# Reordered loads, normalisation on DVE, and weighed heads drained by ACT in a four-layer cross-attention kernel

### What is the reference?

```python
# layer 0 (H=16 heads of 16)
h = layer_norm(x, ln1_w, ln1_b)
q = h @ q_w + q_b;  k = ctx @ k_w + k_b;  v = ctx @ v_w + v_b
x = x + softmax(mask(q k^T / 4)) v @ cproj_w + cproj_b
x = x + gelu_tanh(layer_norm(x, ln2_w, ln2_b) @ fc_w + fc_b) @ proj_w + proj_b
# layer 1 (H=16 of 16): queries from ctx, keys and values from [ctx, x], rmsnorm, MLP of 1024
# layer 2: two cross-attentions with 16 heads of 128, then an MLP of 1024 (exact gelu)
# layer 3: masked self-attention, cross-attention to ctx (16 heads of 16 each), MLP of 1024
```

### What does the change do?

The transfers at the start are issued in another order and in smaller pieces: context before x, the key, value, query and output weights of layer 0 each with a signal of its own, the rows of biases in two pieces, the second mask later and into other memory. The key masks are made in two steps at two places. `xn` moves from GpSimd to DVE in both outer stages. `heads` moves from DVE to ACT in both outer stages. Both order strings are new, in the sequence of steps and in the PSUM banks; the first lines of each are shown.

```diff
-        self.raw["v"], self.raw["o"] = sb("raw v", [P, C, 2 * HK]), sb("raw o", [P, 2, D])
+        raw_vo = sb("raw vo", [P, 2 * C * 2 * HK])
+        self.raw["v"] = raw_vo[:, 0:C * 2 * HK].rearrange("p (c n) -> p c n", c=C)
+        self.raw["o"] = raw_vo[:, C * 2 * HK:].rearrange("p (h n) -> p h n", h=2)
...
-        self.m1_raw = self.A.tiles[1][:, :].bitcast(mybir.dt.int32)
+        self.m1_raw = raw_vo[:, :].bitcast(mybir.dt.int32)
...
-    stats L0 in 0 0, xn L0 in 0 0, stats L0 in 0 1, xn L0 in 0 1, ctx 0 5, stats L0 in 3 0, ctx 1 4, turn_in L0 in 0 0, stats L0 in 1 0, k L0 0 0 2,
-    stats L0 in 3 1, xn L0 in 1 0, xn L0 in 3 0, stats L0 in 2 0, stats L0 in 1 1, xn L0 in 1 1, stats L0 in 2 1, q L0 0 3, ctx 2 7, scores 0,
...
+    ctx 0 7, stats L0 in 0 0, stats L0 in 0 1, xn L0 in 0 0, xn L0 in 0 1, turn_in L0 in 0 7, stats L0 in 1 0, k L0 0 0 1, stats L0 in 1 1,
+    stats L0 in 2 0, residual L0 attn 0, q L0 0 0, stats L0 in 3 0, ctx 1 4, ctx 3 7, residual L0 attn 2, xn L0 in 1 0, xn L0 in 1 1, scores 0, minima 0,
...
-    stats M2 mlp 0 0, xn M2 mlp 0 0, stats M2 mlp 0 1, xn M2 mlp 0 1, stats M2 mlp 1 0, turn_in M2 mlp 0 0, stats M2 mlp 2 0, residual M2 mlp 2,
...
+    stats M2 mlp 0 0, stats M2 mlp 0 1, residual M2 mlp 0, xn M2 mlp 0 0, xn M2 mlp 0 1, stats M2 mlp 2 0, turn_in M2 mlp 0 5, residual M2 mlp 2,
...
+            if st == "A":
+                once("w_o0_loaded" if ly.name == "L0" else "w_one_loaded", 16)
...
+        def normalise(name, of, k, b):
+            event = (name, of, k, b)
+            rstd = part.rstd[k][:, b:b + 1]
+            dve.wait_ge(s["rstd_made"].sem, s["rstd_made"].at(event))
+            if (name, of) == ("L1", "mlp"):
+                i = dve.tensor_scalar(part.xn[k][:, b, :], part.xb[k][:, b, :], rstd, None, ALU.mult)
+            else:
+                i = dve.tensor_scalar(part.xn[k][:, b, :], m.x(k)[:, b, :], part.mv[k][:, b, 0:1], rstd, ALU.subtract, ALU.mult)
+            i.then_inc(s["xn_made"].sem, s["xn_made"].mark(event))
...
-        def heads(n):
-            ly, k, b, _ = units[n]
-            dve.wait_ge(s["weighed"].sem, s["weighed"].at((st, n)))
-            for c in range(C):
-                i = affine(part.OT[b][:, c, :], bank(6)[:, c * P:(c + 1) * P], None, ly.bv[:, c:c + 1])
-            i.then_inc(s["heads_drained"].sem, s["heads_drained"].mark((ly.name, k, b)))
...
-            elif what == "weigh" and units[a[0]][2:] in ENDS:
-                heads(*a)
...
-    def key_masks():
-        dve.wait_ge(s["key_masks_loaded"].sem, 32)
-        dve.tensor_scalar(m.m0[:, :, :].rearrange("p b s -> p (b s)"), m.m0_raw, 0.0, BIG, ALU.is_equal, ALU.mult)
+    def key_mask():
+        dve.wait_ge(s["mask0_loaded"].sem, 16)
+        dve.tensor_scalar(m.m0[:, :, :].rearrange("p b s -> p (b s)"), m.m0_raw, 0.0, BIG, ALU.is_equal, ALU.mult).then_inc(
+            s["mask0_made"].sem, s["mask0_made"].mark("mask"))
+        dve.wait_ge(s["mask0_made"].sem, s["mask0_made"].at("mask"))
+
+    def context_mask():
+        dve.wait_ge(s["mask1_loaded"].sem, 16)
         dve.tensor_scalar(m.m1[:, :, 0, :], m.m1_raw.rearrange("p (b s) -> p b s", b=B), 0.0, BIG, ALU.is_equal, ALU.mult).then_inc(
-            s["key_masks_made"].sem, s["key_masks_made"].mark("masks"))
-        dve.wait_ge(s["key_masks_made"].sem, s["key_masks_made"].at("masks"))
+            s["mask1_made"].sem, s["mask1_made"].mark("mask"))
+        dve.wait_ge(s["mask1_made"].sem, s["mask1_made"].at("mask"))
         dve.wait_ge(s["m1_cleared"].sem, 1)
...
+        def heads(n):
+            ly, k, b, _ = units[n]
+            act.wait_ge(s["weighed"].sem, s["weighed"].at((st, n)))
+            for c in range(C):
+                i = affine(part.OT[b][:, c, :], bank(6)[:, c * P:(c + 1) * P], None, ly.bv[:, c:c + 1])
+            i.then_inc(s["heads_drained"].sem, s["heads_drained"].mark((ly.name, k, b)))
...
-        def normalise(name, of, k, b):
-            event = (name, of, k, b)
-            rstd = part.rstd[k][:, b:b + 1]
-            pool.wait_ge(s["rstd_made"].sem, s["rstd_made"].at(event))
-            if (name, of) == ("L1", "mlp"):
-                i = pool.tensor_scalar(part.xn[k][:, b, :], part.xb[k][:, b, :], rstd, None, ALU.mult)
-            else:
-                i = pool.tensor_scalar(part.xn[k][:, b, :], m.x(k)[:, b, :], part.mv[k][:, b, 0:1], rstd, ALU.subtract, ALU.mult)
...
             if of == "mlp" and name == "L1":
                 pool.wait_ge(s["xn_made"].sem, s["xn_made"].at((name, of, k, SB - 1)))
             elif of == "mlp" and name != "M2":
-                pool.wait_ge(s["out_added"].sem, s["out_added"].at((name, k, SB - 1)))
+                for b in range(SB):
+                    pool.wait_ge(s["out_added"].sem, s["out_added"].at((name, k, b)))
             elif name == "L0":
-                pool.wait_ge(s["rows_loaded"].sem, 16)
+                pool.wait_ge(s["rows0_loaded"].sem, 16)
                 pool.wait_ge(s[f"x_loaded{k}"].sem, 16)
             elif name == "L3c":
-                pool.wait_ge(s["out_added"].sem, s["out_added"].at(("L3s", k, SB - 1)))
+                for b in range(SB):
+                    pool.wait_ge(s["out_added"].sem, s["out_added"].at(("L3s", k, b)))
             elif of == "attn":
                 pool.wait_ge(s["down_added"].sem, s["down_added"].at(("L0" if name == "L1" else "M2", k, SB - 1)))
+            if (name, of) == ("L1", "attn"):
+                pool.wait_ge(s["rows1_loaded"].sem, 16)
...
-    load_tokens(0)
-    load_weights("w_attn0_loaded", 0, 4)
-    for k in range(1, NS):
-        load_tokens(k)
-    sp.dma_start(m.m0_raw, ins["mask_bf1"].partition_broadcast(P)).then_inc(s["key_masks_loaded"].sem, s["key_masks_loaded"].mark(0, 16))
-    sp.dma_start(m.m1_raw, ins["mask_ik0"].partition_broadcast(P)).then_inc(s["key_masks_loaded"].sem, s["key_masks_loaded"].mark(1, 16))
-    sp.dma_start(m.rows[:, :, :].rearrange("p a b -> p (a b)"), ins["rows"].partition_broadcast(P)).then_inc(
-        s["rows_loaded"].sem, s["rows_loaded"].mark("rows", 16))
+    def load_rows(signal, first, until):
+        sp.dma_start(m.rows[:, first:until, :].rearrange("p a b -> p (a b)"), ins["rows"][first * D:until * D].partition_broadcast(P)).then_inc(
+            s[signal].sem, s[signal].mark("rows", 16))
+
+    load_ctx(0)
+    load_x(0)
+    load_weights("w_k0_loaded", 1, 2)
+    load_weights("w_v0_loaded", 2, 3)
+    load_weights("w_q0_loaded", 0, 1)
+    load_ctx(1)
+    load_x(1)
+    sp.dma_start(m.m0_raw, ins["mask_bf1"].partition_broadcast(P)).then_inc(s["mask0_loaded"].sem, s["mask0_loaded"].mark(0, 16))
+    for k in range(2, NS):
+        load_ctx(k)
+        load_x(k)
+    load_weights("w_o0_loaded", 3, 4)
+    load_rows("rows0_loaded", 0, 2)
     load_weights("w_mlp0_loaded", 4, 6)
+    sp.dma_start(m.m1_raw, ins["mask_ik0"].partition_broadcast(P)).then_inc(s["mask1_loaded"].sem, s["mask1_loaded"].mark(1, 16))
+    load_rows("rows1_loaded", 2, len(ROWS))
     load_weights("w_one_loaded", 6, len(WEIGHTS_A))
```

More of the change, by code:

```diff
@@ L294 @@
[L294 to L325, removed]
@@ L326 @@
-    turn_in L1 out 2 1, turn_in L1 out 3 2
+    ctx 0 7, stats L0 in 0 0, stats L0 in 0 1, xn L0 in 0 0, xn L0 in 0 1, turn_in L0 in 0 7, stats L0 in 1 0, k L0 0 0 1, stats L0 in 1 1,
+    stats L0 in 2 0, residual L0 attn 0, q L0 0 0, stats L0 in 3 0, ctx 1 4, ctx 3 7, residual L0 attn 2, xn L0 in 1 0, xn L0 in 1 1, scores 0, minima 0,
+    turn_in L0 in 1 4, xn L0 in 3 0, residual L0 attn 1, ctx 2 7, scores 1, exp 0 0, exp 0 1, v L0 0 0 5, even 0 0, minima 1, even 0 1, k L0 1 0 0,
+    v L0 1 0 3, exp 1 0, stats L0 in 3 1, turn 0 0, q L0 1 2, xn L0 in 2 0, stats L0 in 2 1, xn L0 in 3 1, even 1 0, exp 1 1, turn 0 1, k L0 2 0 7,
@@ new lines @@
+    even 1 1, scores 2, weigh 0, turn 1 0, minima 2, turn 1 1, exp 2 0, scores 3, weigh 1, xn L0 in 2 1, exp 2 1, even 2 0, project 0 7, k L0 3 0 1,
+    project 1 0, stats L0 mlp 0 0, even 2 1, turn_in L0 in 3 7, turn_in L0 in 2 2, turn 2 0, minima 3, exp 3 0, q L0 3 0, stats L0 mlp 0 1, q L0 2 2,
+    exp 3 1, turn 2 1, even 3 0, xn L0 mlp 0 0, even 3 1, v L0 2 0 7, xn L0 mlp 0 1, scores 4, weigh 2, residual L0 mlp 0, turn 3 0, minima 4,
+    turn_in L0 mlp 0 7, turn 3 1, exp 4 0, scores 5, weigh 3, even 4 0, exp 4 1, up L0 0 0 5, project 2 0, up L0 0 2 1, up L0 0 4 0, even 4 1, turn 4 0,
@@ new lines @@
+    up L0 0 6 7, minima 5, project 3 2, turn 4 1, stats L0 mlp 1 0, exp 5 0, scores 6, residual L0 attn 3, exp 5 1, minima 6, weigh 4, even 5 0,
+    down L0 0 0 4, even 5 1, exp 6 0, k L1 0 0 0, down L0 0 1 7, turn 5 0, even 6 0, turn_in L1 in 0 7, project 4 0, stats L0 mlp 1 1, turn 5 1,
+    stats L0 mlp 2 0, exp 6 1, scores 7, xn L0 mlp 1 0, weigh 5, minima 7, turn 6 0, exp 7 0, v L0 3 0 1, even 6 1, exp 7 1, project 5 4, k L1 0 1 2,
+    q L1 0 7, v L1 0 0 1, even 7 0, stats L0 mlp 2 1, even 7 1, turn 6 1, xn L0 mlp 1 1, v L1 0 1 7, scores 8, weigh 6, turn 7 0, turn_in L0 mlp 1 7,
@@ new lines @@
```

(76 more changed lines are left out.)

37 lines of the change are left out of this document (16 added, 21 removed).

### Where does the old version spend its time?

One profiled execution on the slowest core, in us unless ns is written; L12 is line 12 of the kernel. 1 busy time (PEld: TensorE's weight loads), 2 busy tenths in 40 slices (PEclk: granted clock), 3 DMA queues, 4 the chain that ended last, 5 costly groups with the idle time before them and its releaser, 6 DMA issues. The chain is left out here.

```text
span 1144.8 us, 20155 instructions
## 1 busy us (share of the span) xinstructions
PE 1064.5 (93%) x7794; PEld 927.8 (81%) x7794; DVE 747.2 (65%) x1162; ACT 570.6 (50%) x1236; POOL 605.7 (53%) x603
## 2 busy tenths in 40 slices
...
## 3 DMA queue, kind: packets, MB, share of 16 engines
...
## 5 line engine op out<-in xcount | busy, mean ns | idle before, releaser
L1241 POOL TENSOR_TENSOR B tile<-B tile,B rec 128x1024 f32<-128x1024 f32 x32 | 60.7, 1897 | 209.9 <-DVE B rec L914 209.9
L1172 POOL TENSOR_TENSOR A tile<-A tile,A rec 128x1024 f32<-128x1024 f32 x48 | 90.4, 1894 | 113.9 <-DVE A rec L787 113.9
L1080 ACT ACTIVATE B own<-B max 128x8 f32<-128x8 f32 x32 | 6.7, 210 | 195.1 <-DVE B tile L902 195.1
L1039 ACT ACTIVATE A tile<-A tile,A min 128x128 f32<-128x128 f32 (+1 forms) x256 | 92.4, 454 | 1.2 <-DVE A min L780 1.1
L418 PE MATMUL psum<-C hT,weights 128*128 128x256 f32 x352 | 84.2, 393 | 1.6 <-ACT C hT L988 1.6
L988 ACT ACTIVATE B kT<-psum,B bcol 128x1024 f32<-128x1024 f32 x32 | 35.7, 1114 | 98.5 <-PE psum L584 98.5
L418 PE MATMUL psum<-A hT,weights 128*128 128x256 f32 x352 | 82.5, 383 | 0.9 <-ACT A hT L988 0.6
L935 DVE TENSOR_TENSOR x_all<-x_all,psum 128x512 f32<-128x512 f32 x64 | 42.6, 683 | 58.8 <-PE psum L639 58.8
L1039 ACT ACTIVATE C tile<-C tile,C min 128x128 f32<-128x128 f32 x256 | 77.0, 393 | 6.3 <-DVE C min L780 6.3
L418 PEld LDWEIGHTS psum<-C hT,weights 128*128 128x128 f32 x352 | 68.2, 197 | 13.4 <-ACT C hT L988 3.0
L418 PEld LDWEIGHTS psum<-A hT,weights 128*128 128x128 f32 x352 | 65.0, 190 | 14.6 <-issue 4.9
...
## 6 DMA issues: line engine op xcount, KB each, us to landing
...
```

Of the source, the lines that this page charges most:

```text
L1039: i = act.activation(of_head, of_head, ACT.Exp, bias=part.min[:, u % 4, h:h + 1], scale=-1.0)
L1172: pool.tensor_tensor(tile(u, ly.nk), tile(u, ly.nk), part.rec[:, u % 4, 0:ly.per].unsqueeze(2).to_broadcast([P, ly.per, ly.nk]), ALU.mult) ...
L1241: pool.tensor_tensor(tv, tv, m.brec[:, h, :].unsqueeze(2).to_broadcast([P, B, S]), ALU.mult).then_inc(s["normalised"].sem, s["normalised"] ...
```

### How fast was the old version?

| quantity | value |
|---|---|
| median of 3 runs | 1145.59 us (1145.07 to 1145.64) |
| the profiled execution, its own time | 1146.06 us |
| its span in the trace | 1144.8 us |
| busy, TensorE matmul (PE) | 1064.5 us, 93% |
| busy, DVE | 747.2 us, 65% |
| busy, GpSimd (POOL) | 605.7 us, 53% |
| busy, ACT | 570.6 us, 50% |
| mean granted TensorE clock | 0.971 |

### What did the forecast say?

TensorE was taken to bound the kernel, so only gaps could be won: 4 us at the start, 7 us in stage C, 2 us at its start and 1 us ending stage A, together 14 us, giving 1132 us (1123 to 1142 us).

### What happened to the run time?

About level: a run takes 0.48% less time than it did.

The changed kernel takes 1139.9 us (median of 5 runs, 1138.61 to 1140.3) against 1145.07 us for the kernel before in the same comparison (5 runs, 1143.69 to 1145.64): a ratio of 0.9952, with a 95% interval from 0.994 to 0.9964. It is faster, by about 5 us, where 14 us were forecast.

What follows compares the result with a forecast made beforehand.

Steps and rivals of the forecast that it cites:

- the start and the end of stage A: Stage A: keys and first scores 3 to 5 us earlier, counted 4 us; shorter chain of GpSimd steps at its end, 1 us.
- the seam into stage C: Chain at the start of stage C: loses two to three GpSimd steps of 1.22 us each, counted 2 us.
- stage C itself: Two stretches of stage C: xn leaves GpSimd for DVE at 0.4 us each; 7 us won of 10 us of gaps.
- What bounds: Whole kernel: TensorE bounds it, busy 93% of the span; no matmul work goes away, so only gaps can be won.
- the two reasons given: Start of stage A: key weights as third large transfer, and xn on DVE, start keys and first scores 3 to 5 us earlier.
- Stage B, no change counted: Stage B keeps its length; no gap from 100 to 290 us, so nothing is won there.
- The other side: Heads queue on ACT behind exponentials, weighing bank and projections late, kernel ends at 1151 us; slower by over 0.2%: 0.11.

### Why was the prediction wrong?

The main cause of the measured outcome, 5 us won where 14 us were forecast, is this: what lies ahead of stage C (the start and the end of stage A, and the seam into stage C) won about 8 us, where 7 us were counted, and stage C itself, for which 7 us were counted, gave nothing, since the normalisation on DVE there waits out GpSimd's instructions. In a form that does not wait (it also writes out an accumulator, and it leaves out the multiplication by the root), it took 0.47 us and 0.08 us more for reading the accumulator instead of 0.97 us, and the kernel took 1130.9 us instead of 1139.9 us. Stage C then took 258.0 us against 264.9 us before the change: with a short normalisation about the 7 us that were counted were there.

- **What bounds.** The prediction said that TensorE bounds the kernel and that only gaps can be won back. That held: TensorE was busy for 93% of the span before and after, in nearly the same sum (1064.5 and 1061.0 us).
- **The start and the end of stage A, 4 and 1 us counted.** Keys and first scores were to start 3 to 5 us earlier. The keys did, by 3.43 us (13.24 to 9.81 us); the first scores only by 2.15 us (19.18 to 17.03 us), as the matmuls between them ran at the slower pace of the first 14 us (eight for the keys took 3.62 us in place of 2.49 us). At the first matmul of stage B the lead was 5.16 us. That this meets the 5 us counted is luck of terms that cancel: the granted clock from 13 to 40 us was 0.94 in place of 0.87, an estimated 1.9 us, for which the sum had no term of its own, and at the end of the stage TensorE's waits for the normalisation fell by 0.6 us (from 3.2 to 2.55 us), where 1 us was counted. Of the two reasons given, the order of the transfers was not one that can be told: with the transfers back in their old order, the first scores still started at 17.01 us and the kernel took 1140.5 us against 1139.9 us, with overlapping intervals (0.9945 to 0.9971 and 0.994 to 0.9964 of before). The normalisation was one: with stage A's put back on GpSimd, the first scores started at 19.11 us, stage B 12.1 us later, and the kernel took 1152.3 us.
- **Stage B, no change counted, and the seam into stage C, 2 us counted.** TensorE's wait for the first normalised tiles fell from 7.47 to 6.17 us, 1.3 us. A lead of another 1.5 us grew inside stage B, whose code is the same (5.16 us at its start, 6.70 us at its last output projection). There the second stretch at half clock, 1.2 GHz (342.1 us before, 339.0 us after), lasted 3.4 us and not 6.8 us; in the six other kernels that were run, with the same stage B, it lasted 3.4 or 6.8 us or did not come. No term of the sum stands for it, so these 1.5 us are luck.
- **Stage C, 7 us counted: the step that failed.** The prediction put the normalisation on DVE at 0.4 us each, from a drain of half the size with a PSUM source, and concluded that DVE's load stays level when it gives away the heads. The bare duration was right (the shortest took 0.37 us). But the mean in stage C was 0.97 us, 25.1 us over 26 of them in place of 10 us, and DVE rose to 46.1 and 45.0 of 50 us in the two stretches from 960 to 1060 us (43.6 and 41.0 us before). 18 of stage C's 32 took more than 0.5 us, and each of these ended 0.15 to 0.16 us after a GpSimd instruction; the longest two, 2.61 and 2.43 us, stand in a row, and TensorE idled 3.44 us beside them. From its first transposes to the end, stage C took 264.9 us before and 266.7 us after; put back wholly to its old state (order, normalisation and heads), 266.6 us, and the kernel 1139.8 us. A PSUM-source drain was the wrong row to cost from: the normalisation reads and writes SBUF, as GpSimd does, and GpSimd was busy 42 of 50 us. The Trainium skill, page "SBUF — State Buffer", section "Who interferes with whom", lets a tensor_scalar of DVE in a two-port mode and an instruction of GpSimd exclude each other, and exempts the form that writes out its accumulator; by both measurements the trace agrees.
- **The sum.** 14 us less the 7 us of stage C leaves 7 us; measured were 5.2 us against the runs of before in the same comparison. In the two traces the lead was 8.0 us at the start of stage C and 6.2 us at its end; lengths of stage C under the same code differ by up to 2 us.
- **The other side.** The strongest way to a loss was that heads queue on ACT behind exponentials. It did not come: with stage C's heads back on DVE the kernel took 1144.9 us, so the move won about 5 us. The prediction had the heads leave DVE so that its load stays level, and that step was needed: even without the heads, DVE was busy 46.1 and 45.0 of 50 us.

What stays open: how much the order strings won by themselves, as the old strings were not run with the new places of work except in stage C as a whole; how much of the 9 us in stage C is the wait itself and how much the clock that fell behind it; and whether a full normalisation that does not wait for GpSimd can be had, as the fast form left out the multiplication by the root.
